# One tile in four of a scatter moved into the next edge pass of a four-layer graph network

**Profiler page.** One profiled execution on the slowest core, in us unless ns is written; L12 is line 12 of the kernel. 1 busy time (PEld: TensorE's weight loads), 2 busy tenths in 40 slices (PEclk: granted clock), 3 DMA queues, 4 the chain that ended last, 5 costly groups with the idle time before them and its releaser, 6 DMA issues. The chain is left out here.

```text
span 4333.1 us, 79842 instructions
## 1 busy us (share of the span) xinstructions
PE 3153.8 (73%) x17271; PEld 2171.0 (50%) x17271; DVE 3257.4 (75%) x13837; ACT 2581.3 (60%) x6287; POOL 2946.2 (68%) x3350
## 2 busy tenths in 40 slices
PE   3777777666376556648878588888888886788883
PEld 2777777444222124326666455555555554444442
DVE  6999999677433377757666389999989998587777
ACT  2999999433144324432222178888888887555553
POOL 3555555387777427755666578888888887577775
PEclk9999999888699879878888799999999998899986
DMA  4888887688477568844555355665555553554441
GB/s 147 295 292 290 292 293 277 226 271 262 157 250 244 167 198 257 255 147 104 106 105 100 63 185 196 198 200 200 198 190 200 198 196 131 171 146 139 139 131 41
DMA packets 577619, 829.25 MB, mean 191 GB/s; under 512 B 97371, under 2 KB 300425, under 8 KB 577494
## 3 DMA queue, kind: packets, MB, share of 16 engines
q1 hardware_dynamic: 499094, 716.87, 50.0%
q0 software_dynamic: 78400, 111.04, 10.5%
HBM read 445.33 MB, written 386.98 MB: 192 GB/s over the span
## 5 line engine op out<-in xcount | busy, mean ns | idle before, releaser
L580 PE MATMUL bank<-ident,arena 128*128 128x128 f32 (+1 forms) x4508 | 703.8, 301 | 817.4 <-POOLq L719 282.7
L580 PEld LDWEIGHTS bank<-ident,arena 128*128 128x128 f32 (+1 forms) x4508 | 538.0, 151 | 1103.3 <-POOLq L719 302.2
L684 POOL DMA_INDIRECT arena<-state,index_now x392 | 415.0, 1059 | 195.6 <-issue 108.1
L876 ACT ACTIVATE arena<-arena,na_shift,na_rstd 128x128 f32<-128x128 f32 x1274 | 510.2, 480 | 22.5 <-POOLq L854 12.0
L698 POOL DMA_INDIRECT state<-arena,put_now x392 | 408.2, 1041 | 151.5 <-issue 100.9
L1167 DVE BATCH_NORM_STATS2 bank<-arena 128x6 f32<-128x128 f32 x2352 | 501.7, 281 | 0.0
L849 POOL DMA_INDIRECT arena<-in_x_dram,index_now x392 | 372.4, 950 | 174.7 <-issue 94.7
L707 POOL DMA_INDIRECT readout<-arena,add_now x196 | 317.3, 1619 | 217.2 <-issue 102.5
L1140 ACT ACTIVATE arena<-arena,shift,rstd 128x128 f32<-128x128 f32 x784 | 321.3, 485 | 0.0
L915 DVE BATCH_NORM_STATS2 na_stats<-arena 128x6 f32<-128x128 f32 x1568 | 320.7, 277 | 0.0
L1056 POOL TENSOR_TENSOR arena<-arena,n_beta 128x512 f32<-128x512 f32 x196 | 250.1, 1276 | 83.3 <-DVE rstd L1216 68.1
(11 more groups left out here) (317 smaller groups left out, 8267.6 us busy)
## 6 DMA issues: line engine op xcount, KB each, us to landing
state<-arena SPq DMA_DIRECT2D x196, 512.0 KB
readout<-zeros SPq DMA_DIRECT2D x198, 256.0 KB, 5.2
arena<-in_x_dram SPq DMA_DIRECT2D x98, 512.0 KB, 4.9
arena<-readout SPq DMA_DIRECT2D x196, 256.0 KB
arena<-state SPq DMA_DIRECT2D x196, 256.0 KB
state<-arena SPq DMA_DIRECT2D x196, 256.0 KB, 3.0
out_dram<-arena SPq DMA_DIRECT2D x196, 256.0 KB, 3.0
arena<-goes_on SPq DMA_DIRECT2D x147, 256.0 KB, 3.8
```

Of the source, the lines that this page charges most:

```text
L580: last = pe.transpose(to[0:width, k * P:(k + 1) * P], of[:, k * width:(k + 1) * width], ident[:])
L684: pool.indirect_dma_start(out=ring[(u + 2) % 4][:, k * P:(k + 1) * P], out_offset=None, in_=table, in_offset=bass.IndirectOffsetOnAxis(ap= ...
L876: return act.activation(tiles_of(to)[k], tiles_of(of)[k], ACT.Identity, bias=shifts[(u - 1) % 2][:, c:c + 1], scale=n_rstd[(u - 1) % 2][:, ...
```

**Timings so far.**

| | before |
|---|---|
| median of 3 runs | 4331.44 us |
| profiled execution, its own time | 4334.87 us |
| its span | 4333.1 us |
| TensorE / VectorE busy | 3153.8 (73%) / 3257.4 us (75%) |
| ScalarE / GpSimd busy | 2581.3 (60%) / 2946.2 us (68%) |
| granted TensorE clock, mean | 0.912 |
| pass of sums, 1560 to 1925 us: DMA share, GB/s | 0.73, 231 |
| third edge pass, 1950 to 2460 us: DMA share, GB/s | 0.49, 93 |

**Reference program.**

```python
# layer 1: attention sums over the edges of a destination
out = segment_sum(alpha[:, None] * x_l[src], dst) + bias
x = layernorm(x + leaky_relu(out, 0.01))                      # x2
# layer 2: readout at the source of each edge, from x2 at its destination
h = tanh(x @ W_sim + b_sim)
weights = sigmoid((h @ w_vec + b_vec)[:, 0])
readout = segment_sum(x[dst] * weights[dst][:, None], src)
x = layernorm(x + x + (relu(readout @ W1 + b1) @ W2 + b2))
```

**Change tried.** Of each group's four scatters of x2, tiles 0 to 2 stay in the pass of sums. Tile 3 is scattered in the third edge pass, from the rows of `dst2` that this pass loads anyway (ring `rows`, lag 0), before the wait for the adds of the last group. It needs the put indexes there, so `put_now` is copied in that pass too, in its order of groups from last to first. The new transfers have semaphores of their own (`placed`).

```diff
         def pool_program(pool, step_done, name, groups, gathers, scatter, steps, first_full, end_full, norms=0,
-                         put=None, add_index=None):
+                         put=None, add_index=None, scatter_tiles=range(K), plain=None):
...
-            scattered = Tally(pair(f"{name}_scattered") if scatter else (), K if scatter else 0)
+            scattered = Tally(pair(f"{name}_scattered") if scatter else (), len(scatter_tiles) if scatter else 0)
+            plain_lag, plain_ring, plain_table, plain_tiles = plain or (None, None, None, ())
+            placed = Tally(pair(f"{name}_placed") if plain else (), len(plain_tiles))
...
+            put_lag = plain_lag if plain else at_lag
...
-                if put is not None and (not isinstance(t, int) or 0 <= t - at_lag < groups):
-                    pool.tensor_copy(put_now[u % 2][:], put(t - at_lag)).then_inc(indexed, 1)
+                if put is not None and (not isinstance(t, int) or 0 <= t - put_lag < groups):
+                    pool.tensor_copy(put_now[u % 2][:], put(t - put_lag)).then_inc(indexed, 1)
...
                 start_gathers(t, u)
+                if plain and (not isinstance(t, int) or 0 <= t - plain_lag < groups):
+                    for k in plain_tiles:
+                        pool.indirect_dma_start(
+                            out=plain_table,
+                            out_offset=bass.IndirectOffsetOnAxis(ap=put_now[u % 2][:, k:k + 1], axis=0),
+                            in_=plain_ring[(u - plain_lag) % 4][:, k * P:(k + 1) * P], in_offset=None,
+                            bounds_check=N - 1, oob_is_err=False).then_inc(placed.add(u % 2), 16)
                 if scatter and (not isinstance(t, int) or 0 <= t - at_lag < groups):
                     if add_index is None:
-                        for k in range(K):
+                        for k in scatter_tiles:
...
                 gathered.wait(pool, (u - 1) % 2)
                 scattered.wait(pool, (u - 1) % 2)
+                placed.wait(pool, (u - 1) % 2)
...
+        X2_NOW = 3
...
                     pool_program(pool, step_done, "l1c", GROUPS, [], (6, d2, tables[1]), STEPS, *RANGE,
-                                 put=put_at_last)
+                                 put=put_at_last, scatter_tiles=range(X2_NOW))
...
                     pool_program(pool, step_done, "l2", GROUPS, [], (6, summed, readout),
-                                 STEPS, *RANGE, add_index=add_now)
+                                 STEPS, *RANGE, put=lambda b: put_at_last(GROUPS - 1 - b), add_index=add_now,
+                                 plain=(0, rows, tables[1], range(X2_NOW, K)))
```

More of the change, by code:

```diff
@@ L733, in pool_program @@
                 scattered.enter(i, first_full)
+                placed.enter(i, first_full)
                 copies[1] = (i - first_full) * per_step
@@ L739, in pool_program @@
             scattered.leave(trips)
+            placed.leave(trips)
             copies[0] += (trips - 1) * UNROLL * per_step
@@ L743, in pool_program @@
                 body(t, t % UNROLL)
-            scattered.wait(pool, 0)
-            scattered.wait(pool, 1)
+            for parity in range(2):
+                scattered.wait(pool, parity)
+                placed.wait(pool, parity)
         def put_at_last(b):
```

**Estimate beforehand.** The prediction took GpSimd's chain of indirect transfers to bound both passes. From 4331 us, less 47 us in the sums, plus 22 us in the third edge pass, it forecast 4306 us, range 4275 to 4338 us.

**Outcome.** Run time went down by 1.4%.

The change takes 62.5 us off: 4269.28 us (median of 4 runs, 4266.02 to 4273.7) against 4331.76 us (median of 4 runs of the kernel before). The ratio is 0.9858, its 95% interval 0.9841 to 0.9876. The profiled execution has a span of 4264.3 us.

The account below looks back on a forecast made before the run.

Parts of the forecast that it names:

- That GpSimd bounds the sums, and VectorE does not yet: Pass of sums: GpSimd's chain sets the 6.8 us step; VectorE waits for it in 42 of 49 steps, 71.6 us.
- The size of the gain in the sums, 0.95 us a step and 47 us in all: Pass of sums: one scatter fewer frees up to 1.29 us a step; 0.95 taken, times 49 groups, -47 us.
- part of the step's transfers do not shrink: Pass of sums: reason given for taking only 0.95 us of a scatter's 1.29 us as gain per step.
- That VectorE hardly binds afterwards: Pass of sums: VectorE's own chain stands about 1.7 us below the step, so it hardly limits the gain.
- The cost in the third edge pass, 0.45 us a step and 22 us: Third edge pass: copy, notice and scatter take 2.95 us against a 2.5 us landing wait, +0.45 us in 49 steps, +22 us.
- The chain named: Third edge pass: index copy 0.4 to 1.2 us, 0.88 us, scatter 1.0 to 1.4, 0.3 to first add; 2.6 to 3.9 us.
- The way to slower: Third edge pass: full-length copies and delayed landing, +1.4 us a step, +69; sums give only -34; 4366 us; slower 0.12.

**Why the prediction was right in its direction and too small in size.**

**The main cause.** In the pass of sums GpSimd's own work set the step: four indirect scatters at 1.29 us from start to start where nothing disturbs them, the copy of the put indexes, and 0.88 us until the next scatter could start. VectorE stood still for 1.7 us in 42 of its 49 steps. Taking one scatter out brought the step from 6.81 to 5.52 us, and the pass, its tail and the turn to the next pass down by 75.0 us in the two profiled executions. With the fourth scatter left out of the sums and made nowhere else the kernel took 4259.58 us against 4330.01, a fall of 70.4 us, more than the 62.5 us of the whole change. It is the issue on GpSimd that counts and not what is written: with the fourth scatter still issued but all its indexes out of bounds the kernel took 4330.86 us against 4330.01, and each such scatter still held GpSimd 1.17 us on average. (The queue carried as many packets as before in that run, so it separates the issue from the bytes and not from the packets.)

**That GpSimd bounds the sums, and VectorE does not yet: right.** VectorE's wait for GpSimd fell from 71.6 us in 42 steps to 2.7 us in 2.

**The size of the gain in the sums, 0.95 us a step and 47 us in all: the step that failed.** The prediction read 1.29 us a scatter, and then took only 0.95 us, because "part of the step's transfers do not shrink". No row asked for that discount. The step fell by 1.29 us in this pair of executions (1.15 us against the shortest step seen with four scatters), over 48 intervals 62 us. Another 13 us, which were in no term, came behind VectorE's last group. In the last steps, where the copy takes only 0.2 us, GpSimd's scatters came round every 5.91 us before the change (1909.93 to 1915.84) and every 4.62 us after it (1837.22 to 1841.84), and from the last scatter to VectorE's first operation of the next pass it was 14.9 us before and 10.8 us after. The cause of that last fall stays open. Together the 70.4 us are 1.44 us for each of the 49 groups.

The transfers did not hold the sums back. In the window of the sums the DMA engines were 0.78 busy at 248 GB/s before the change:

```profile
1560.00:1890.00 330.00, 230.63 (x1023) 134.00 (x1021) 240.62 (x913) 137.97 (x329) 227.00 (x219) 0.92 0.78 248
```

and 0.93 busy at 297 GB/s after it (columns: stretch, its length, busy us of TensorE, its weight loads, VectorE, ScalarE and GpSimd, granted clock, DMA share, GB/s):

```profile
1557.00:1822.00 265.00, 205.15 (x1008) 125.94 (x1006) 239.47 (x906) 135.34 (x324) 177.72 (x176) 1.00 0.93 297
```

The page of the kernel before already showed that there was room: in 40 slices of its span, an earlier pass ran at up to 295 GB/s.

```profile
GB/s 147 295 292 290 292 293 277 226 271 262 157 250 244 167 198 257 255 147 104 106 105 100 63 185 196 198 200 200 198 190 200 198 196 131 171 146 139 139 131 41
```

**That VectorE hardly binds afterwards: only just, and by luck.** The prediction put VectorE's chain 1.7 us under the step. That is its wait in the 42 steps that waited; over all 49 it is 1.5 us, and the floor came out 1.3 us under the step: two scatters left out instead of one brought a step of 5.48 us, 0.06 us less, and the kernel was 76.4 us under the one before instead of 70.4. The change stops where VectorE's chain of about 5.4 to 5.5 us begins; had GpSimd's work fallen further, it would have been wasted.

**The cost in the third edge pass, 0.45 us a step and 22 us: right in sign, too large.** With all four scatters left in the sums and the fourth tile scattered once more in the edge pass the kernel took 4343.45 us against 4330.01, 13.4 us more; in the full change the pass grew by 12.7 us. The chain named was the right one: copy of indexes, 0.9 us of notice, scatter, 0.3 us, and only then the first add. In a typical step after the change it takes 3.24 us (2071.66 to 2074.90), inside the 2.6 to 3.9 us that the prediction gave it (its own terms add up to 2.6 to 3.8) and above the 2.95 us that it took. The error was its start. The prediction laid the whole chain behind the last add's end; in the trace it begins 0.57 us before it (2071.66 against 2072.23), so the way from the last add to the next first was 2.67 us, not 2.95, against a landing wait of 2.4 to 2.5 us. The scatter fills the wait nearly exactly. With the indexes copied in the edge pass and nothing scattered there the kernel still took 6.2 us more (4336.25 against 4330.01), although the median gap between the adds' groups stayed at 2.5 us: the adds themselves had grown, from 1619 to 1635 ns on average, and lay further apart. That part of the cost, some 3 us in the trace, was in nobody's sum and its cause is open.

**The way to slower, in which the copy meets VectorE's long operations and the scatter delays the adds' landing, +69 us in the edge pass: its first condition came true, its price did not.** The copy did meet long operations of VectorE there: it took 1.01 us instead of about 0.2 in most steps. Most of that was absorbed by the landing wait of 2.5 us and the rest was not: with a copy of 1.01 us the gap was 2.67 us, with one of 1.24 us it was 2.89 us. The same chain with a copy of 0.2 us would take less than the landing wait, so what the scatter cost in the gaps came from this meeting (an estimate: 3.24 us less 0.8 us of copy and less the 0.57 us is 1.9 us; no run took the meeting away). The adds' landing kept its median of 3.5 us.

Both errors, the gain too small by 23 us (by the times) to 28 us (by the traces) and the cost too large by some 9, pointed the same way, so 4306 us was forecast and 4269 us came, below the range's low end of 4275.

**What to carry to other kernels.**

Where an engine's issue time sets the step, move issues, not bytes: put them into a stretch where the same engine waits for a landing anyway, and price the whole chain that comes along (the index copy, its notice, the dispatch), counted from where the chain's first instruction really starts and not from the last record's end. Move only as much as brings the donor down to the next engine's chain. A discount for "other things that do not shrink" needs a row of its own, such as a rate that no other pass of the kernel exceeds, and the steps behind the last group belong in the sum.

**What the runs showed of the hardware.**

A copy of 128x4 integers on GpSimd takes 0.19 to 0.25 us when it meets nothing. The longer ones ended with a VectorE operation: in the sums before the change 42 of the 49 copies took more than 0.3 us, and each of them ended within 0.08 us of the end of a VectorE operation of 128x512. One copy stood at 1807.91 for 1.22 us beside this operation:

```profile
1807.89 1.28 DVE L1711 TENSOR_TENSOR_SCAN arena<-arena 128x512 f32<-128x512 f32 x1
```

and after the change one stood at 1704.57 for 0.71 us beside this one:

```profile
1704.55 0.69 DVE L1715 SCALAR_TENSOR_TENSOR arena<-arena 128x512 f32<-128x512 f32 x1
```

In the edge pass the copy that ran from 2071.66 to 2072.67 ended with the VectorE operation of line 1873 that ran from 2071.95 to 2072.64. Four such operations follow one another there, and the copy had begun in the one before, so it lasted through the rest of one and the whole of the next. All these operations read two tensors in SBUF. The Trainium skill, page "GPSIMD Engine Reference", section "Specifications", says that GpSimd shares its SBUF interfaces with VectorE and contends with instructions that have two SBUF inputs; the trace agrees, and adds the size, up to the whole of a VectorE instruction. In the sums 26 of the 49 copies ended with the 1.28 us scan before the change and none after it, but this is not where the gain came from: in another kernel with four scatters only 10 did, the average copy was as short as after the change (0.53 against 0.54 us, 0.76 us in the execution before), and its step was still 6.66 us.

Issuing an indirect scatter of 128 rows held GpSimd 0.97 to 0.98 us at the least whether its rows were written or out of bounds, an indirect add 1.55 us. The Trainium skill, page "DMA: Bandwidth & Descriptors", section "Anatomy of one DMA — SWDGE (gpsimd) path", calls descriptor generation "small, variable". No trace here splits this time into its parts; but GpSimd's time in these instructions as a whole was not small for this kernel, it set the pass.

The granted clock of TensorE in the sums was 0.92 before the change and 1.00, the level of 2.4 GHz, after it. TensorE was idle for 99 of 330 us before and for 60 of 265 us after. The clock was not what gained the time: at the head of its steps VectorE waited for TensorE in only 2 of 49 before the change, 2.6 us in all.
